# Two instructions fewer in each reciprocal square root, and two small matmuls fewer in each tile, in a fused attention and feed-forward kernel

### What does this kernel compute?

```python
# x: [32, 2048, 1024]; M = 128, HIDDEN = 3072
x = x + _layernorm(attn(_layernorm(x), Wk, bk, Wv, bv, Wq, bq, Wo, bo))
x = x + _layernorm(ffn(_layernorm(x), w_gate, w_up, w_down))

def _layernorm(x, axis=-1, eps=1e-5):
    m = jnp.mean(x, axis=axis, keepdims=True)
    v = jnp.var(x, axis=axis, keepdims=True)
    return (x - m) / jnp.sqrt(v + eps)

# attn: k, v, q = projections of x to M; then over the sequence
def step(state, kvq):
    k_t, v_t, q_t = kvq
    out_t = jnp.einsum('bij,bj->bi', state, q_t)
    state = DECAY * state + LR * jnp.einsum('bi,bj->bij', v_t, k_t)
    return (state, out_t)
# y = outs @ Wo.T + bo

# ffn: int32 weights, scaled by 1/127
h = jax.nn.silu(x @ w_gate.T) * (x @ w_up.T)
return h @ w_down.T
```

### Which lines change?

The third VectorE step of a reciprocal square root (the multiply and add on `t_`) now writes the int32 tile itself, and the conversion copy that did so is gone. The result is read in place: `rr` is a view of the int32 tile as f32, and the closing copy is gone. A list has 15 steps instead of 17. In `build_A` the two matmuls of 128x128 that wait for the first layer norm's results and write into bank 4, two steps of AQ, are gone too.

```diff
-        rr = [sbuf(f"rr_{i}", [128, GPB], F32) for i in range(4)]
+        rr = [ui[i][:].bitcast(F32) for i in range(4)]
...
                 lambda: P.emit("dve", lambda E: E.tensor_copy(t_[:, cs], u[:, cs].bitcast(I32)), reads=(ku,), writes=(kt_,)),
-                lambda: P.emit("dve", lambda E: E.tensor_scalar(t_[:, cs], t_[:, cs], -0.5, MAGIC, ALU.mult, ALU.add), reads=(kt_,), writes=(kt_,)),
-                lambda: P.emit("dve", lambda E: E.tensor_copy(i_[:, cs], t_[:, cs]), reads=(kt_,), writes=(ki,)),
+                lambda: P.emit("dve", lambda E: E.tensor_scalar(i_[:, cs], t_[:, cs], -0.5, MAGIC, ALU.mult, ALU.add), reads=(kt_,), writes=(ki,)),
             ]
-            for _ in range(3):
+            for it_ in range(3):
+                wlast = (ki,) if it_ < 2 else (ki,) + tuple(("rr", pt, b) for b in range(lo, hi))
...
-                    lambda: P.emit("dve", lambda E: E.tensor_mul(y, y, t_[:, cs]), reads=(ki, kt_), writes=(ki,)),
+                    lambda wlast=wlast: P.emit("dve", lambda E: E.tensor_mul(y, y, t_[:, cs]), reads=(ki, kt_), writes=wlast),
                 ]
-            steps.append(lambda: P.emit("dve", lambda E: E.tensor_copy(r_[:, cs], y), reads=(ki,),
-                                        writes=tuple(("rr", pt, b) for b in range(lo, hi))))
...
-            for jkey in ((("agg", 0, 0),), (("rr", 0, 0),)):
-                A.append(lambda jkey=jkey: P.emit("pe", lambda E: E.matmul(
-                    bank[4][:, 0:128], identb[:], identb[:], start=True, stop=True),
-                    reads=jkey + (("ident",),), writes=(("bank", 4),), inc=0))
```

### Where does the old version spend its time?

How to read it: one execution, slowest core, us unless ns; L and a number is a source line. 1 busy time by engine, 2 the same in 40 slices (tenths; PEclk the granted TensorE clock), 3 DMA queues, 4 the chain that set the end, 5 groups by cost and what they waited for, 6 DMA issues and landing times.

```text
span 2726.9 us, 53490 instructions; the slowest of 8 cores (2710.8 to 2726.9 us)
## 1 busy us (share of the span) xinstructions
PE 2362.9 (87%) x17856; PEld 1682.0 (62%) x17856; DVE 1619.3 (59%) x5570; ACT 610.2 (22%) x1633; POOL 62.9 (2%) x85
## 2 busy tenths in 40 slices
PE   2878888889889899889889889899888898898897
PEld 1546666666666666666666666666666666666665
DVE  4535665566665666665566665665665655655653
ACT  1222122222122222122222122221222221222211
POOL 4310000000000000000000000000000000000000
PEclk7989999999999999999999999999999999999999
DMA  9950000000000000000000000000000000000000
GB/s 146 136 66 26 32 32 32 32 1 32 32 32 32 32 1 32 32 32 32 32 1 32 32 32 32 32 1 32 32 32 32 20 14 32 32 32 32 1 17 32
DMA packets 76414, 90.61 MB, mean 33 GB/s; under 512 B 56432, under 2 KB 56560, under 8 KB 76144
## 3 DMA queue, kind: packets, MB, share of 16 engines
q0 software_dynamic: 57136, 20.06, 7.1%
q1 hardware_dynamic: 19008, 67.12, 6.8%
HBM read 73.67 MB, written 33.55 MB: 39 GB/s over the span
## 4 chain that ended last, share of the span: by engine, by line
PE 55%; DVE 21%; issue 8%; DMA 5%; ACT 4%; DVEq 4%; ACTq 2%; POOL 0%; POOLq 0%
PE pb L552 17%; PE pb L531 15%; PE pb L541 15%; DVEq L660 4%; DVE hT L561 4%; DMA wu_sb<-wub 4%; DVE X L433 3%; PE pb L339 3%; ACT x1T L259 2%; ACTq L660 2%; ACT x1T L263 2%; DVE X L428 2%; DVE ui L238 2%; DVE tt L235 1%; DVE tt L236 1%
## 5 line engine op out<-in xcount | busy, mean ns | idle before, releaser
L552 PE MATMUL pb<-x3T,wu_sb 128*128 128x256 bf16 x6144 | 812.7, 276 | 86.4 <-DVE hT L561 76.4
L541 PE MATMUL pb<-x3T,wg_sb 128*128 128x256 bf16 x6144 | 807.9, 275 | 57.3 <-DVE x3T L519 34.9
L531 PE MATMUL pb<-wd_sb,hT 128*128 128x512 bf16 x3072 | 804.9, 387 | 0.0
L541 PEld LDWEIGHTS pb<-x3T,wg_sb 128*128 128x128 bf16 x6144 | 595.0, 99 | 271.1 <-issue 90.2
L552 PEld LDWEIGHTS pb<-x3T,wu_sb 128*128 128x128 bf16 x6144 | 589.7, 98 | 200.2 <-issue 127.4
L546 ACT ACTIVATE hT<-pb 128x256 bf16<-128x256 f32 x768 | 293.0, 382 | 1651.5 <-PE pb L541 1568.3
L561 DVE TENSOR_TENSOR hT<-hT,pb 128x256 bf16<-128x256 bf16 x768 | 321.7, 419 | 514.5 <-PE pb L552 505.2
L531 PEld LDWEIGHTS pb<-wd_sb,hT 128*128 128x128 bf16 x3072 | 303.7, 99 | 217.4 <-issue 22.3
L433 DVE SCALAR_TENSOR_TENSOR X<-pb,rr,X 128x512 f32<-128x512 f32 x128 | 96.1, 751 | 10.8
L238 DVE TENSOR_TENSOR ui<-ui,tt 128x2 f32<-128x2 f32 (+1 forms) x480 | 77.0, 160 | 39.7 <-issue 3.5
L247 DVE BATCH_NORM_STATS2 bn_B<-pb 128x6 f32<-128x512 f32 x128 | 83.5, 688 | 26.1 <-PE pb L418 26.1
(11 more groups left out here) (81 smaller groups left out, 1414.7 us busy)
## 6 DMA issues: line engine op xcount, KB each, us to landing
X<-x SPq DMA_DIRECT2D x64, 512.0 KB, 3.7
out<-X SPq DMA_DIRECT2D x64, 512.0 KB, 2.8
wg_sb<-wgb POOLq DMA_DIRECT2D x24, 256.0 KB, 14.7
wu_sb<-wub POOLq DMA_DIRECT2D x24, 256.0 KB, 16.0
wd_sb<-wdb POOLq DMA_DIRECT2D x24, 256.0 KB, 15.8
wq_sb<-wqT POOLq DMA_DIRECT2D x1, 256.0 KB, 9.5
wk_sb<-wkT POOLq DMA_DIRECT2D x1, 256.0 KB, 19.4
wv_sb<-wvT POOLq DMA_DIRECT2D x1, 256.0 KB, 21.3
```

The costliest lines, as they stand in the source:

```text
L531: mm(lambda E, j=j, jp=jp, lb=lb, dh=dh, dbk=dbk: E.matmul(bank[dbk][:], hT[:, jp * 256 + lb * 128: jp * 256 + (lb + 1) * 128], wd_sb[:, j ...
L541: mm(lambda E, j=j, dc=dc: E.matmul(bank[2][:, 0:256], wg_sb[:, j * 1024 + dc * 128: j * 1024 + (dc + 1) * 128], x3T[:, dc * 256:(dc + 1) ...
L552: mm(lambda E, j=j, dc=dc: E.matmul(bank[3][:, 0:256], wu_sb[:, j * 1024 + dc * 128: j * 1024 + (dc + 1) * 128], x3T[:, dc * 256:(dc + 1) ...
```

### How long did it take before?

| what | value |
|---|---|
| time, median of 2 runs | 2720.66 us (2718.72 to 2722.6) |
| profiled execution, its own time | 2728.43 us |
| span of the slowest core in it (core 6) | 2726.9 us |
| TensorE matmuls (PE) busy | 2362.9 us, 87% |
| VectorE (DVE) busy | 1619.3 us, 59% |
| ScalarE (ACT) busy | 610.2 us, 22% |
| mean granted TensorE clock, share of full | 0.972 |
| L231 / L240, count and mean of one | 160 x 165 ns / 160 x 163 ns |
| L589 / L593 (scale / add to X of half a row), mean | 410 ns / 692 ns |

### What was expected?

TensorE was taken to bound the kernel, waiting for VectorE about 6 us a tile. Terms of 1.7 - 1.2 - 0.2 + 1.7 = 2.0 us a tile, 64 us, were weighed to 48: 2769 us, range 2705 to 2808.

### Faster or slower?

Change in run time: +3.2%.

The changed kernel takes 2814.24 us (median of 11 runs) against 2722.88 us before (10 runs): a ratio of 1.0325, 95% interval 1.0311 to 1.0338, which is 88 us slower. In some executions of either kernel the cores of one die or of both ran at a lower granted clock and took longer; the medians count these, the ratios here and in the experiments leave them out, so the difference is 88 us and not the 91 us between the medians. A difference in us is always the ratio less one, times 2722.9.

A forecast was written before the change was run, and what follows sets the result against it.

The forecast's parts named there:

- The removed steps lie mostly off the path by themselves: Ten VectorE steps fewer per tile, at most 2.4 us; few lie on the path, the shorter queue and new places count.
- The X addition moves ahead of the x1T copies: First batch's X addition moves from block 6 to 5; q projection waits 3.4 us, in all 1.7 us more a tile.
- The second output projection finds X ready: Second output projection now stands behind up and down matmuls and finds X ready: 1.2 us less a tile.
- The hT wait of 2.4 us at the second apply: TensorE's wait for hT at the second apply, 2.4 us, was claimed to keep its place.
- The clock costs 1.7 us more in each tile: The new 3.4 us wait probably brings a second low-clock stretch, near 1.2 GHz, costing about 1.7 us a tile.
- The sum of 64 us: Over 32 tiles: 1.7 - 1.2 - 0.2 + 1.7 = 2.0 us a tile, 64 us, weighed to 48 us.
- the smaller waits: TensorE's smaller waits in a tile were claimed to give back 0.2 us.
- the case without a clock term: The same sum without the cost of a second low-clock stretch: 10 us slower in all.
- The strongest way to the other side: Less VectorE backlog shrinks xhat and hT waits and keeps the clock up: 1.5 us a tile returned, near 2672 us.

### Why the prediction had the direction right and the size wrong

The main cause of the slowdown is the order, not the work. The ten VectorE steps and two small matmuls that the change takes out of a tile are worth 61 us of gain: with empty steps in their places the kernel took 2668.7 us, 0.9775 of the time of the kernel before in the same rounds. But the steps are dealt out by count between the feed-forward matmuls (gate, up and down of each block), so shorter lists move everything behind them. With all the work kept and only the places changed the kernel took 1.0559 of the time before, 152 us more. The X addition of the tile before is the largest single piece: put back alone, it took the changed kernel from 1.0325 to 0.9960 of the time before, 99 us. The whole 88 us divide as follows, each piece from the ratios of two kernels that differ in it alone:

| piece | measured by | us |
|---|---|---|
| work removed, every place kept | 0.9775 | -61 |
| xhat, transposes and x1T copies four steps earlier | 0.9702 - 0.9775 | -20 |
| attention from the q projection on four to ten steps earlier | 0.9960 - 0.9702 | +70 |
| X addition of the tile before in block 5 instead of 6 | 1.0325 - 0.9960 | +99 |
| sum | 1.0325 | +88 |

The pieces are steps from one kernel to the next, so they add up by construction. The intervals of the ratios, about 0.003 to either side, leave each piece uncertain by some 10 us. The independent tests are the order alone with all the work kept, 152 us, where the table gives -20 + 70 + 99 = 149, and the X addition moved with everything else in place, 96 us against 99.

The prediction was 2769 us with a range of 2705 to 2808 us, and gave 0.50 to a change within 2% and 0.42 to slower by over 2%; the time was 2814 us, slower by 3.25% and above the range. Step by step:

1. *The removed steps lie mostly off the path by themselves; the order counts.* Right as to the order. The work was undervalued: the prediction set 0.2 us a tile for it beside the backlog in its timeline, and it gave 61 us, 1.9 us a tile, once nothing moved. VectorE is 59% busy over the span, but TensorE has two long waits for it in each tile: for xhat, and for hT at the second apply (the addition of the second batch's attention output to X, L433, which stands ahead of an hT product). With the places kept the xhat and hT waits fell by 11 and 18 us, 0.9 us a tile for ten steps of 0.24 us, and the time that the low clock took, (1 - clock) x span, fell from 65 to 38 us. The Trainium skill, "VectorE: DVE Perf Modes", section "Rules for kernel authors", says of chained operations to minimize their count. This case agrees only where the places were kept: -61 us so, +88 us as the change was made.

2. *The X addition moves ahead of the x1T copies, and the q projection waits 3.4 us for them.* Right, and the largest piece. In the trace after, the addition runs for 2.2 us, the copies stand behind it and the projection waits 2.77 us; with the addition put back the x1T wait fell from 84.1 to 19.9 us in all and the time by 99 us. The waits for xhat and x1T together were put at +1.7 us a tile, 54 us; they rose by 53.6 - 18.5 = 35 us, 1.1 us a tile.

3. *The second output projection finds X ready, 1.2 us less.* Right as to that wait: 39.1 us fell to 8.6, 1.0 us a tile.

4. *The hT wait of 2.4 us at the second apply keeps its place.* This is the step that failed. The wait stayed at its place, but the hT waits together rose from 76.4 to 118.0 us, +41.6, a term that the sum did not have. About 10 us of it is this wait, which averaged 2.2 us before (it was 2.1 in two tiles of three) and 2.5 after; about 32 us are new waits of some 0.3 us in the blocks ahead of it. The credit of step 3 was paid back here: the second output projection moved behind the down matmuls, and in the timelines the statistics of its result slide behind the hT product into the next block. With only xhat, transposes and copies moved the hT waits were 63.7 us and the X waits about 38; with the attention steps moved as well they were 110.4 and 8.6. That shift of the attention steps, in which the prediction saw a gain of 1.2 us a tile beside the new wait for x1T, cost 70 us, of which x1T has 19. I had counted the instructions at the second apply alone and not how late VectorE comes to it.

5. *The clock costs 1.7 us more in each tile, 54 us.* The mechanism was there, and the term was too large. A low stretch (some 4 us at a granted clock near 0.6, close to the level of 1.2 GHz) does cost 1.7 us, but it is not there in every tile before, and after the change there is not a second one in every tile. Summed over windows of 2 us from 150 to 2640 us of the slowest core, what the clock took is 46 us before and 67 us after, in units of 1.7 us some 27 and 39 stretches; by the mean clock of the 8 cores over the whole span the difference is +26 us.

6. *The sum of 64 us, weighed to 48.* Terms 2 and 5 were too large by 19 and 28 us and term 4 too small by 42; the credit of step 3 and the smaller waits, put at 38 and 6 us, gave 8 and some 12 us less, and 10 us are not assigned. That the full sum, 2787 us, comes within 27 us of the measured time is partly luck, since the two terms that were too large made up for the missing one. Mixing it with the case without a clock term moved the forecast further off, and the upper end of 2808 us left no room for a missed wait.

7. *The strongest way to the other side, less backlog and a clock that stays up.* It is what the work does when nothing moves (granted clock 0.984 to 0.988, 2668.7 us), near the 2672 us named. The order kept the kernel from it.

The Trainium skill, "TensorE: Matmul & The Clock Gate", section "Part 1: The HAM clock gate", says that the array is throttled by default and that activity releases it, with half rate and full rate as the levels. The trace agrees as to the levels: with the X addition put back alone, a group of 8 up matmuls behind a wait of 2.74 us took 1.87 us at a granted clock of 0.59, where such a group takes 1.03 us at a clock of 1.00.

### What carries over to other kernels?

Where work is dealt out by counting steps, taking a step out is two changes: less work, and a new place for everything behind it. Put an empty step in its place first and measure that; only then move things, one group at a time. Before moving a long operation of a side engine, look at what that engine must hand over next, and count its lateness block by block, not only the wait in front of which it stands.

### What was not expected?

The largest piece hardly depends on the others: the X addition in block 5 cost 96 us with the attention steps in place (where TensorE waited for xhat) and 99 us with them shifted (where it waited for x1T). In both cases 2.0 us of its 2.2 us became a wait of TensorE in every tile, and the clock's low stretches came on top.

The clock took part in the gain as well as in the loss. What it took between 150 and 2640 us was 46 us before, 67 after and 15 with the places kept. TensorE's wait at the second apply averaged 2.2, 2.5 and 1.8 us in these three, and after the change the wait of 2.77 us for x1T came beside it. But the length of a wait alone does not decide. In the kernel before, 16 of the 30 waits at the second apply that can be read were followed by a low stretch, several of them waits of 2.1 us, while two waits of 2.46 us were not. With the X addition put back alone this wait averaged 2.5 us and the clock took 40 us, less than before. What else starts a low stretch stays open here.
